# Self-attention scores, softmax and values on 64x64 blocks, with a GpSimd subtraction, one exponential and a VectorE sum per unit

## The edit

Scores are made only for the 64x64 blocks of one sequence: eight matmuls with 64 stationary columns, into the upper or the lower 64 rows of the bank, in place of four with 128. Row p of the tiles behind them is then a token of one of two sequences, and a unit has 256 columns instead of 512. VectorE adds the 64-wide mask that the cross-attention has already, and takes the maximum without its sign turned; GpSimd subtracts it; ScalarE takes one exponential of 256 columns; VectorE sums and takes the reciprocals. There are two transposes in place of four. The product with the values is eight matmuls over 64 rows each, those of the upper rows into bank 6, those of the lower into bank 7, and the copies that follow read the two banks in the order of the tokens. Bank 7 is thus shared with the prepared transposes, with waits between the two; the banks of the values and the output projection move to 4 and 5. GpSimd's rope additions of a unit now have the subtraction between them.

```diff
@@ -30,14 +30,14 @@
 UNITS = TILES * KC
 M_ORDER = (1, 2, 3, 0)
 MASK_BANKS = ((4, 5, 7, 4), (4, 5, 7, 4))
-XT_BANKS = (2, 5, 3, 4)
+XT_BANKS = (2, 5, 3, 6)
 EPS = 1e-5
...
         c[:, lo:hi] = a
 
     put("ident", np.eye(P))
-    p, j = np.arange(P)[:, None], np.arange(P)[None, :]
-    put("mask", np.where((p // S == j // S) & (j <= p), 0.0, NEG))
-    put("xmask", np.where(np.arange(S)[None, :] <= p % S, 0.0, NEG))
+    put("xmask", np.where(np.arange(S)[None, :] <= np.arange(P)[:, None] % S, 0.0, NEG))
     cos, sin = rope_tables(S, HD)
     scale = np.float32(HD) ** np.float32(-0.5)
     put("cosq", cos.T * scale)
@@ -96,7 +94,8 @@
         def sem(name):
             return stack.enter_context(nc.semaphore(name))
 
-        bank = [stack.enter_context(nc.psum_tensor(f"bank{i}", [P, 512], F32)) for i in range(8)]
+        banks = stack.enter_context(nc.psum_tensor("banks", [P, 8 * 512], F32))
+        bank = [banks[:, i * 512:(i + 1) * 512] for i in range(8)]
 
 
         cst = sb("cst", [P, CONST_N])
@@ -149,13 +148,13 @@
         cos_t = [sbm(f"cos_t{i}", [P, CN]) for i in range(2)]
         sin_t = [sbm(f"sin_t{i}", [P, CN]) for i in range(2)]
         qk = [[sbm(f"qk{h}{i}", [P, CN]) for i in range(2)] for h in range(2)]
-        masked = [sbm(f"masked{h}", [P, CT, P]) for h in range(2)]
-        nmax = [sbm(f"nmax{h}", [P, CT]) for h in range(2)]
-        expd = [sbm(f"expd{h}", [P, CT, P]) for h in range(2)]
+        masked = [sbm(f"masked{h}", [P, CT, S]) for h in range(2)]
+        rmax = [sbm(f"rmax{h}", [P, CT]) for h in range(2)]
+        expd = [sbm(f"expd{h}", [P, CT, S]) for h in range(2)]
         rsum = [sbm(f"rsum{h}", [P, CT]) for h in range(2)]
         rrec = [sbm(f"rrec{h}", [P, CT]) for h in range(2)]
-        probs = [sbm(f"probs{h}", [P, CT, P]) for h in range(2)]
-        probsT = sbm("probsT", [P, CT, P])
+        probs = [sbm(f"probs{h}", [P, CT, S]) for h in range(2)]
+        probsT = sbm("probsT", [P, CT // 2, P])
         vals = [sbm(f"vals{c}", [P, CT, 2 * HD]) for c in range(2)]
         with ExitStack() as early:
             cx2 = early.enter_context(nc.sbuf_tensor("cx2", [P, B, XC], F32))
@@ -243,7 +242,9 @@
         scores_done = sem("scores_done")
         mask_done = sem("mask_done")
         max_done = sem("max_done")
+        shift_done = sem("shift_done")
         exp_done = sem("exp_done")
+        sum_done = sem("sum_done")
         recip_done = sem("recip_done")
         probs_done = sem("probs_done")
         probsT_ps_done = sem("probsT_ps_done")
@@ -323,7 +324,12 @@
         wv = (wv_hi, wv_lo)
         wo = (wo_hi, wo_lo)
         ao = (ao_hi, ao_lo)
-        BQ, BK, BS, BT_, BAV, BW0, BW1, BP = bank
+        BQ, BK, BS, BT_, BW0, BW1, BAV, BP = bank
+        AV = (BAV, BP)
+        AV_ORDERED = banks[:, 6 * 512:].rearrange("p (b n) -> p b n", n=512)[:, :, 0:CN // 2].rearrange("p b (a q) -> p a b q", q=S)
+
+        def ordered(tile):
+            return tile[:, :].rearrange("p (a b q) -> p a b q", b=2, q=S)
 
         def needed(value):
 
@@ -464,14 +470,20 @@
 
                 pool.memset(kblk[:, 1, i * (B // 4):(i + 1) * (B // 4), :, :], 0.0).then_inc(kblk_zeroed, 1)
 
-            def rope_add(it, u):
+            def rope_add(it, u, i):
                 h, n = u % 2, it * 4 + u
-                for i in range(2):
-                    pool.wait_ge(qk_sin[i], n + 1)
-                    if i == 0:
-                        if needed(n - 1):
-                            pool.wait_ge(scores_done, n - 1)
-                    pool.tensor_tensor(qk[h][i][:, :], cos_t[i][:, :], sin_t[i][:, :], ALU.add).then_inc(qk_roped[i], 1)
+                pool.wait_ge(qk_sin[i], n + 1)
+                if i == 0:
+                    if needed(n - 1):
+                        pool.wait_ge(scores_done, n - 1)
+                pool.tensor_tensor(qk[h][i][:, :], cos_t[i][:, :], sin_t[i][:, :], ALU.add).then_inc(qk_roped[i], 1)
+
+            def shift(it, u):
+
+                h, n = (u - 1) % 2, it * 4 + u - 1
+                pool.wait_ge(max_done, n + 1)
+                pool.tensor_tensor(masked[h][:, :, :], masked[h][:, :, :],
+                                   rmax[h][:, :].unsqueeze(2).to_broadcast([P, CT, S]), ALU.subtract).then_inc(shift_done, 1)
 
             def normalise(it, u):
 
@@ -480,7 +492,7 @@
                 if needed(n - 1):
                     pool.wait_ge(probsT_ps_done, n - 1)
                 pool.tensor_tensor(probs[h][:, :, :], expd[h][:, :, :],
-                                   rrec[h][:, :].unsqueeze(2).to_broadcast([P, CT, P]), ALU.mult).then_inc(probs_done, 1)
+                                   rrec[h][:, :].unsqueeze(2).to_broadcast([P, CT, S]), ALU.mult).then_inc(probs_done, 1)
 
             def iteration(it, mode):
                 for u in range(4):
@@ -492,7 +504,11 @@
                             lo_o(it)
                             if mode != "end":
                                 lo_qk(0, it + 1)
-                        rope_add(it, u)
+                        rope_add(it, u, 0)
+                    if has(mode, u, 1):
+                        shift(it, u)
+                    if has(mode, u, 0) and mode != "last":
+                        rope_add(it, u, 1)
                     if has(mode, u, 1):
                         normalise(it, u)
                     if mode == "first":
@@ -625,20 +641,17 @@
 
             def exponentials(it, u):
                 h, n = (u - 1) % 2, it * 4 + u - 1
-                act.wait_ge(max_done, n + 1)
+                act.wait_ge(shift_done, n + 1)
                 if needed(n - 1):
                     act.wait_ge(probs_done, n - 1)
-                for t in range(CT):
-                    i = act.activation(expd[h][:, t, :], masked[h][:, t, :], ACT.Exp, bias=nmax[h][:, t:t + 1],
-                                       scale=1.0, accum_out=rsum[h][:, t:t + 1])
-                i.then_inc(exp_done, 1)
+                act.activation(expd[h][:, :, :], masked[h][:, :, :], ACT.Exp).then_inc(exp_done, 1)
 
             def copy_probsT(it, u):
                 n = it * 4 + u - 2
                 act.wait_ge(probsT_ps_done, n + 1)
                 if needed(n):
                     act.wait_ge(av_done, n)
-                act.activation(probsT[:, :, :], BT_[:, :].rearrange("p (t n) -> p t n", t=CT), ACT.Copy).then_inc(probsT_done, 1)
+                act.activation(probsT[:, :, :], BT_[:, 0:CN // 2].rearrange("p (t n) -> p t n", t=CT // 2), ACT.Copy).then_inc(probsT_done, 1)
 
             def copy_v(it, c):
                 act.wait_ge(v_done, it * 2 + c + 1)
@@ -650,7 +663,7 @@
             def ao_high(it, u):
                 n, c, h = it * 4 + u - 2, ((u - 2) % 4) // 2, u % 2
                 act.wait_ge(av_done, n + 1)
-                act.activation(ao_hi[c][h][:, :], BAV[:, :], ACT.Copy).then_inc(ao_hi_done, 1)
+                act.activation(ordered(ao_hi[c][h]), AV_ORDERED, ACT.Copy).then_inc(ao_hi_done, 1)
 
             def iteration(it, mode):
                 for u in range(4):
@@ -790,9 +803,12 @@
                 pe.wait_ge(qk_roped[1], n + 1)
                 if needed(n):
                     pe.wait_ge(mask_done, n)
-                for t in range(CT):
-                    cols = slice(t * P, (t + 1) * P)
-                    mm = pe.matmul(BS[:, cols], qk[h][0][:, cols], qk[h][1][:, cols], start=True, stop=True)
+                for j in range(CT // 2):
+                    for b in range(2):
+                        for t in range(2):
+                            seq = slice((4 * j + 2 * t + b) * S, (4 * j + 2 * t + b + 1) * S)
+                            mm = pe.matmul(BS[t * S:(t + 1) * S, (2 * j + b) * S:(2 * j + b + 1) * S], qk[h][0][:, seq], qk[h][1][:, seq],
+                                           start=True, stop=True)
                 mm.then_inc(scores_done, 1)
 
             def transpose_probs(it, u):
@@ -800,8 +816,8 @@
                 pe.wait_ge(probs_done, n + 1)
                 if needed(n):
                     pe.wait_ge(probsT_done, n)
-                for t in range(CT):
-                    mm = pe.transpose(BT_[:, t * P:(t + 1) * P], probs[h][:, t, :], ident)
+                for j in range(CT // 2):
+                    mm = pe.transpose(BT_[:, j * P:(j + 1) * P], probs[h][:, 2 * j:2 * j + 2, :].rearrange("p b n -> p (b n)"), ident)
                 mm.then_inc(probsT_ps_done, 1)
 
             def attend(it, u):
@@ -811,8 +827,12 @@
                 pe.wait_ge(v_copied, 2 * it + c + 1 if u >= 2 else 2 * it - 1 + c)
                 if needed(n):
                     pe.wait_ge(ao_lo_done, n)
+                pe.wait_ge(prep_copied, prepared[0])
                 for t in range(CT):
-                    mm = pe.matmul(BAV[:, t * P:(t + 1) * P], vals[c][:, t, h * HD:(h + 1) * HD], probsT[:, t, :], start=True, stop=True)
+                    for b in range(2):
+                        rows = slice(b * S, (b + 1) * S)
```

(26 more changed lines are left out.)

## The program it belongs to

```python
# x: (16, 64, 256), HEADS = 16, HEAD_DIM = 128
x = x + attn(layernorm(x), w_qkv, w_out)
x = x + xattn(layernorm(x), ctx, ctx, q_norm_w, k_norm_w, wx_out)
x = x + ffn(layernorm(x), A, B, Wr, br)

def attn(x, w_qkv, w_out):
    q, k, v = split_heads(x @ w_qkv)              # (16, HEADS, 64, 128) each
    q = q * cos + rotate_half(q) * sin
    k = k * cos + rotate_half(k) * sin
    scores = einsum('bhid,bhjd->bhij', q, k) * scale
    scores = where(causal, scores, -inf)
    attn = softmax(scores)                        # rows of 64
    out = einsum('bhij,bhjd->bhid', attn, v)
    return merge_heads(out) @ w_out
```

## Baseline

| | |
|---|---|
| time, median of 3 runs | 372.49 us (371.23 to 374.76) |
| profiled execution, its own time | 370.53 us, span 368.6 us |
| PE busy | 339.7 us, 92% (2510 instructions) |
| PEld busy | 292.7 us, 79% |
| DVE busy | 270.9 us, 73% (520) |
| ACT busy | 248.7 us, 67% (603) |
| POOL busy | 216.9 us, 59% (184) |

### Profiler output for the unedited kernel

The page is one execution under the profiler, slowest core; times in us unless marked ns, Lnnn a source line. Parts: engine busy times, 40 slices in busy tenths (PEclk is TensorE's granted clock), DMA queues, the critical chain, the costliest instruction groups (busy, mean ns, idle before and its releaser), DMA issues.

```text
span 368.6 us, 7432 instructions
## 1 busy us (share of the span) xinstructions
PE 339.7 (92%) x2510; PEld 292.7 (79%) x2510; DVE 270.9 (73%) x520; ACT 248.7 (67%) x603; POOL 216.9 (59%) x184
## 2 busy tenths in 40 slices
PE   0888999999999999999999999999868889979896
PEld 0676989999999999999999999999864444467786
DVE  5999867767758676576865767576788999886834
ACT  2556688788787788888778777877541567646540
POOL 8756975775575477467557556657523588862100
PEclk9999999999999999999999999999999999999899
DMA  7670120101012002000200200022500000000002
GB/s 238 159 201 1 29 86 1 31 26 60 0 28 85 0 28 85 0 8 23 82 0 28 85 0 28 3 26 34 57 0 2 0 2 3 3 0 2 0 30 85
DMA packets 22050, 14.38 MB, mean 39 GB/s; under 512 B 10632, under 2 KB 21904, under 8 KB 22032
## 3 DMA queue, kind: packets, MB, share of 16 engines
q1 hardware_dynamic: 22032, 14.14, 14.7%
HBM read 12.04 MB, written 1.05 MB: 36 GB/s over the span
## 4 chain that ended last, share of the span: by engine, by line
PE 68%; DVE 17%; ACT 5%; issue 4%; POOL 4%; DMA 1%; SPq 0%; ACTq 0%; POOLq 0%; DVEq 0%
PE bank L784 20%; PE bank L845 11%; PE bank L829 10%; PE bank L795 7%; PE bank L815 7%; PE bank L967 3%; PE bank L804 3%; PE bank L1001 2%; DVE xn L1100 2%; DVE sin_t L1157 2%; DVE fhm_lo L1366 2%; POOL xprobs L553 1%; ACT expd L632 1%; DVE xsc L1309 1%; DMA xr<-in_x 1%
## 5 line engine op out<-in xcount | busy, mean ns | idle before, releaser
L474 POOL TENSOR_TENSOR qk<-cos_t,sin_t 128x512 f32<-128x512 f32 x64 | 82.5, 1289 | 84.1 <-DVE sin_t L1157 84.1
L632 ACT ACTIVATE expd<-masked,nmax 128x128 f32<-128x128 f32 x128 | 49.9, 391 | 34.7 <-DVE nmax L1168 34.7
L1155 DVE TENSOR_TENSOR cos_t<-bank,cst 128x512 f32<-128x512 f32 x64 | 43.8, 685 | 32.6 <-ACT swapped L624 32.6
L623 ACT ACTIVATE swapped<-bank 64x512 f32<-64x512 f32 x64 | 38.1, 595 | 14.8 <-PE bank L784 13.8
L1157 DVE TENSOR_TENSOR sin_t<-swapped,cst 128x512 f32<-128x512 f32 x64 | 47.8, 746 | 0.0
L784 PE MATMUL bank<-xT_hi,wqk_hi 128*128 128x512 f32 x128 | 43.4, 421 | 1.7 <-DVE cos_t L1155 1.0
L784 PE MATMUL bank<-xT_lo,wqk_hi 128*128 128x512 f32 x128 | 40.0, 394 | 0.0
L784 PE MATMUL bank<-xT_hi,wqk_lo 128*128 128x512 f32 x128 | 39.9, 393 | 0.0
L624 ACT ACTIVATE swapped<-bank 64x512 f32<-64x512 f32 x64 | 37.8, 590 | 0.8
L1188 DVE TENSOR_TENSOR ao_lo<-bank,ao_hi 128x512 fp32r<-128x512 f32 x32 | 22.0, 688 | 20.2 <-ACT ao_hi L653 20.1
L815 PE MATMUL bank<-probsT,vals 128*128 128x128 f32 x256 | 34.1, 276 | 2.9 <-DVE ao_lo L1188 1.4
(11 more groups left out here) (150 smaller groups left out, 802.0 us busy)
## 6 DMA issues: line engine op xcount, KB each, us to landing
w_st<-in_L_attn_w_qkv SPq DMA_DIRECT2D x24, 256.0 KB, 3.2
wo_st<-in_L_attn_w_out SPq DMA_DIRECT2D x8, 256.0 KB, 2.8
xr<-in_x SPq DMA_DIRECT2D x4, 256.0 KB, 3.6
kblk<-kT SPq DMA_DIRECT2D x16, 64.0 KB, 3.1
out<-xn SPq DMA_DIRECT2D x8, 128.0 KB, 1.7
cx<-in_ctx SPq DMA_DIRECT2D x3, 256.0 KB, 7.2
xn<-in_L_ffn_A SPq DMA_DIRECT2D x1, 512.0 KB, 4.0
xn<-in_L_ffn_B SPq DMA_DIRECT2D x2, 256.0 KB, 5.1
```

Of the source, the lines that this page charges most:

```text
L474: pool.tensor_tensor(qk[h][i][:, :], cos_t[i][:, :], sin_t[i][:, :], ALU.add).then_inc(qk_roped[i], 1)
L623: act.activation(swapped[i][0:S, :], bk[S:P, :], ACT.Copy)
L632: i = act.activation(expd[h][:, t, :], masked[h][:, t, :], ACT.Exp, bias=nmax[h][:, t:t + 1], scale=1.0, accum_out=rsum[h][:, t:t + 1])
L1155: dve.tensor_tensor(cos_t[i][:, :].rearrange("p (b n) -> p b n", n=S), bk[:, :].rearrange("p (b n) -> p b n", n=S), cos.unsqueeze(1).to_br ...
```

## Timing with the edit

Change in run time: +2.0%.

The changed kernel took 377.3 us (ten runs, 375.96 to 380.65), the kernel before 371.2 us in the same comparison (ten runs, 368.29 to 374.76): 1.020 times as long, with a 95% interval of 1.016 to 1.025. The prediction was 343 us.

A forecast was written before the change was run, and what follows sets the result against it. TensorE was taken to bound the self-attention; about 1.1 us saved a unit gives 35 us over 32 units, with some 5 us lost again: 372.5 - 35 + 5 = 343 us, range 333 to 359.

The forecast's parts named there:

- TensorE sets the pace in the self-attention: Self-attention stage: the chain of waits is TensorE alone, 32 units of 7.75 us on average; other engines have room.
- the row tiles gain as the column tiles do: Product with the values, on two row tiles: taken to fall to 0.45 us like the scores, though no row showed it.
- the scores on column tiles fall to 0.45 us: Self-attention scores: on two column tiles running side by side, from 0.89 to about 0.45 us a unit.
- The transposes' term: Self-attention transposes: from four to two a unit, 0.43 to 0.22 us.
- -1.1 was forecast: Whole self-attention unit: scores, values product and transposes together save about 1.1 us, 35 us over 32 units.
- the ends, the shared bank and a late GpSimd: Some 5 us taken off the gain for latency at the stage's ends, shared bank 7 and units with GpSimd late.
- the strongest way to the other side: Small tiles don't overlap and GpSimd's subtraction delays the next scores, 0.4 us a unit: about 380 us; slower had chance 0.05.

## Afterwards

### Why the prediction was wrong

**The main cause.** TensorE bounds the self-attention after the change as before it, and the change gave it no less time to spend: 7.81 us a unit, against 7.75. The product with the values, cut in row tiles of 64 rows, is 0.15 us longer a unit and makes the projection behind it 0.20 longer. That takes back more than the 0.29 us that everything else in a unit gained (7.75 to 7.46). With that one step on all 128 rows again the kernel took 369.3 us instead of 377.3 (a unit of 7.46 us instead of 7.81). Bank 7, shared between the product with the values and the prepared transposes, is the second cause: with the bank free as well it took 364.0 us, 1.8% less than the 370.6 us of the kernel before (interval 1.0 to 2.6%). Both runs mix the two sequences of a tile and so only measure. What the shared bank costs beside the row tiles wasn't run.

The unit, piece by piece (from the chains of waits, each piece from where the one before ends; the last column from the starts of the projections; the matmuls' ends are modelled by the profiler, so a boundary between two pieces is less sure than their sum):

| us | q, k projection | scores | transposes | values / output | times values | unit |
|---|---|---|---|---|---|---|
| before | 2.74 | 0.89 | 0.44 | 2.87 / 2.73 | 0.89 | 7.75 |
| changed | 2.94 | 0.62 | 0.37 | 2.87 / 2.83 | 1.04 | 7.81 |
| times values on 128 rows | 2.74 | 0.62 | 0.37 | 2.87 / 2.83 | 0.89 | 7.46 |
| scores with 128 columns | 2.97 | 0.89 | 0.22 | 2.87 / 2.83 | 1.04 | 7.96 |
| both, bank 7 free | 2.74 | 0.89 | 0.22 | 2.88 / 2.83 | 0.89 | 7.59 |

**That TensorE sets the pace in the self-attention** was right. It was busy for 180.00 of the 180 us from 60 to 240 us in every kernel run here. With the softmax of before put back and all else as changed, the unit stayed at 7.81 us.

**That the row tiles gain as the column tiles do, 0.45 us a unit.** This is the step that failed: they cost 0.35 instead. The rows that were read showed only column tiles side by side (32 and 64 stationary columns); the prediction admitted that no row showed it for row tiles and took the same. Row tiles also start side by side, 6 to 7 ns apart. But a pair comes every 0.112 us, with 64 moving columns and with 128 alike, and 0.108 to 0.112 us is also the pitch of the full matmuls with 128 columns that they replace. Eight pairs are then as long as the eight records of before: no gain, and all of the 0.35 us lies at the two changes of shape. The moving columns weren't what bound these tiles; that the loads of 128 stationary columns did fits the starts but isn't shown alone. The Trainium skill has the packing in "TensorE: Matmul & The Clock Gate", in the part on packing small matmuls: small row tiles run at once, about 4 ns apart, with a measured speedup of 3.07 for four tiles of 512 columns. The starts 6 to 7 ns apart here come near it; the speedup doesn't carry over to 64 columns against 128 stationary ones, and here the measurement decides.

**That changing tile shape is free.** The prediction didn't name this cost. Pieces whose instructions are unchanged show it: the projection behind row tiles takes 2.94 us and behind full tiles 2.73 to 2.75, and two transposes behind column tiles take 0.37 and behind full tiles 0.22. By the starts of the records, the row tiles' cost is 0.09 us ahead of the first pair, 0.05 ahead of the second, 0.17 behind the last and 0.03 inside the projection that follows, 0.34 in all. The kernel before shows such a gap already: in its cross-attention the last record on 32-wide tiles and the next step's first full one start 0.150 us apart (at 312.41 and 312.56 us), where the groups of small tiles start 0.056 to 0.080 apart. The Trainium skill says in "TensorEngine Tiling (Array Packing)", under Key Properties, that changing the tiling mode drains TensorE. The trace agrees, in that the step behind starts 0.201 us behind the last row tile and 0.031 behind the last full one.

**That the scores on column tiles fall to 0.45 us, and the transposes by 0.22.** The transposes' term was right: 0.44 to 0.22, once no change of shape stands ahead of them. For the column tiles' pairs alone 0.45 was right too, as eight pairs 58 ns apart are 0.46; what it left out is the change of shape on both sides. The scores took 0.62, a fall of 0.27, and the transposes pay 0.15 of it back. With the product with the values on all rows and bank 7 free, the unit was 7.59 us with full scores and 7.46 with column tiles, so their net gain is 0.13 us a unit. The terms that the runs showed are then -0.22 (transposes), -0.13 (column tiles), +0.35 (row tiles) and +0.05 (output projection, half of 0.10, unexplained): +0.05 us a unit, where 7.81 - 7.75 is 0.06 and -1.1 was forecast. The range reached up to 359 us for row tiles that run one after another, that is, without a gain; it had no room for row tiles that cost time, nor for the changes of shape.

**That the ends, the shared bank and a late GpSimd cost some 5 us.** The size was right, in part by luck, since GpSimd's lateness in the middle never came and the clock wasn't in the term. Of 6.6 us more span, 3.3 are there at the sixth unit, 1.4 come in the 26 units behind it, 1.9 in the tail, where TensorE was at its lower clock for 13.7 us against 6.8 before.

**That the strongest way to the other side is GpSimd coming too late.** The prediction had about 380 us for small tiles that don't overlap and a GpSimd that is too late for the next scores. The kernel did end there, at 377.3, but by neither: the small tiles overlapped, and TensorE never waited for GpSimd in the middle, although the subtraction mostly took 1.1 us, not the estimated 0.6. With the softmax of before put back alone, without that subtraction, the kernel took 375.3 us, 2 less, and the two intervals overlap.

### What to carry to other kernels

Before small matmuls are cut into tiles, ask for each step which side bounds it: halving the moving columns gained nothing here where the stationary columns stayed at 128. Entering and leaving a tile shape cost 0.35 us a step for the row tiles, and about 0.29 for the column tiles (eight pairs save 0.42, 0.13 was left). A step of under 1 us between projections of 128x128 tiles is best left in their shape, unless the tiles save clearly more than that. The cost shows up partly in steps whose instructions didn't change, so compare the length of a whole unit and not the changed step's line. A buffer that is shared for the sake of such a step is to be charged with its waits where the pipeline fills, and with the clock that falls behind them.

### What the runs showed of the hardware that was not expected

Side by side in the array means starts of 6 to 7 ns apart, for row tiles and for column tiles; the pitch of a pair was 0.058 us with 64 stationary columns and 0.112 us with 128.

One GpSimd subtraction of 128x256 took about 0.61 us (6 of 32) or 1.06 to 1.13 us (26 of 32), by what VectorE did when it started. In the changed kernel's timeline it is long where VectorE's product of two SBUF operands (L1183) has just begun:

```profile
132.02 0.68 DVE L1183 TENSOR_TENSOR sin_t<-swapped,cst 128x512 f32<-128x512 f32 x1
132.05 1.12 POOL L485 TENSOR_TENSOR masked<-masked,rmax 128x256 f32<-128x256 f32 x1
```

and short where it starts beside the product that reads PSUM (L1181):

```profile
241.79 0.68 DVE L1181 TENSOR_TENSOR cos_t<-banks,cst 128x512 f32<-128x512 f32 x1
241.95 0.62 POOL L485 TENSOR_TENSOR masked<-masked,rmax 128x256 f32<-128x256 f32 x1
```

In all 26 long ones L1183 had begun 0.03 to 0.36 us earlier; in none of the 6 short ones had it. Once it began 0.08 us behind the subtraction (at 257.94 us): the subtraction stayed at 0.61 us, and L1183 took 1.08 instead of 0.68. The two were seen together in the trace and not taken apart by a run.
